# Packed 64x64 score blocks, row 1's projections ahead of row 0's chain, and two-bank exponentials in a decoder layer

## The diff under test

It has three parts.

1. In the first attention the causal matrix is cut into 64x64 blocks, of which 10 of 16 are kept instead of three 128x128 tiles. The blocks of two heads with the same row half are packed into five banks, so there are 40 softplus of 512 columns per row in place of 48, the silu of a head is 1280 columns wide in place of 1536, and a threshold 320 in place of 384. Each pair of heads takes 14 score matmuls of 256 columns in place of 6 of 512, and a head takes seven value matmuls of 256 columns in place of three of 512. The mask becomes two selections on half of the partitions each. V1 gets a third slot, whose projection starts at token 64.
2. Iteration 0 has its own order, FIRST: the projections of row 1 come ahead of the rest of row 0's chain on TensorE, VectorE and ScalarE, and GpSimd and the DMA queue split and stack row 1's keys and queries ahead of row 0's cross-attention work.
3. For the last row an exponential covers two banks (1024 columns), alternating between the pairs SS and ZM.

```diff
@@ -64,12 +64,16 @@
...
 AHEAD = 3
-NAT_AT = {6: 0, 8: 1}
-NZ = 3 * NH
+NAT_AT = {5: 0, 7: 1}
+QB = 64
+HEAD = 5 * BR * QB
+NZ = 5 * NH // 2
+GZ = 10
 NX = KV * NT
...
 BETWEEN = ("m", "x0", "up7", "av0", "m", "h7", "av1", "x1", "m", "av2", "up8", "exp", "copy", "h8", "nat", "x1d", "norm", "down8", "x2", "m", "ctxT", "s", "ln3", "x2d", "m", "y1", "s", "x3", "s", "n1", "x3d", "m", "x4", "n2", "s", "m", "s", "s", "keys", "x4d", "s", "x5", "n3", "xb", "m", "p1", "s", "x5d", "n4", "m", "x6", "x6d", "s", "m", "x7", "x7d", "s", "m", "s", "p2", "out3")
+FIRST = ("x0", "av0", "x1", "av1", "x1d", "av2", "copy", "x2", "x2d", "x3", "x3d", "exp", "keys", "x4", "x4d", "nat", "x5", "x5d", "x6", "x6d", "x7", "x7d", "norm", "ctxT", "y1", "n1", "n2", "xb", "n3", "p1", "n4", "p2")
 S2_EARLY = 2 * BETWEEN.count("s")
@@ -114,6 +118,11 @@
...
+
+def head_at(p):
+
+    return p // 4 * 4 + (0, 2, 1, 3)[p % 4]
@@ -271,7 +280,8 @@
...
         AV2 = ZMA[:, 1:3, :]
-        S = [bank(f"S{i}") for i in range(2)]
+        SS = ctx.enter_context(nc.psum_tensor("SS", [P, 2, 512], F32))
+        S = (SS[:, 0, :], SS[:, 1, :])
         MISC = bank("MISC")
@@ -421,9 +431,12 @@
...
                     store(i - 3)
+                if i == 0:
+                    stack_keys1(1)
+                    stack_queries1(1)
                 if i < B:
                     write_queries2(i)
-                if i + 1 < B:
+                if 1 <= i < B - 1:
                     stack_queries1(i + 1)
@@ -530,22 +544,25 @@
...
-                pool.wait_ge(sem["zsp"], at("zsp", b, 3 * h + 3))
-                for j in (0, 2):
-                    v = PRB[:, h % 8, j, :, :]
-                    last = pool.affine_select(out=v, in_=v, compare_op=ALU.is_ge, fill=0.0, base=0,
-                                              pattern=[[0, BR], [1, P]], channel_multiplier=-1)
-                last.then_inc(sem["masked"], 1)
+                pool.wait_ge(sem["zsp"], at("zsp", b, 5 * (h // 2) + (5 if h % 2 else 3)))
+                for r, done in ((0, "top_masked"), (1, "masked")):
+                    own = PRB[half(r), head_at(h) % 8, 256 * r:256 * r + 512].rearrange("p (u b t) -> p u b t", u=2, b=BR)
+                    pool.affine_select(out=own, in_=own, compare_op=ALU.is_ge, fill=0.0, base=0,
+                                       pattern=[[0, 2 * BR], [1, QB]], channel_multiplier=-1).then_inc(sem[done], 1)
+                    pool.wait_ge(sem[done], at(done, b, h + 1))
...
                 rsqrt(b, OST[:, 2, :], OST[:, 1, :], None, "on_var", "on_rstd")
+                pool.wait_ge(sem["on_rstd"], at("on_rstd", b, 1))
                 masked(0)
                 rsqrt(b, OST[:, 4, :], OST[:, 3, :], D * 1e-6, "on_ms", "on_r")
+                pool.wait_ge(sem["on_r"], at("on_r", b, 1))
                 for h in range(1, 4):
...
                 pool.tensor_tensor(LM[:, 1, :], INVE[:], LM[:, 0, :], ALU.pow).then_inc(sem["lexp"], 1)
+                pool.wait_ge(sem["lexp"], at("lexp", b, 1))
@@ -593,21 +611,27 @@
...
                     rsqrt(i - 3, LST3[:, 3, :], LST3[:, 2, :], None, "ln3_var", "ln3_rstd")
+                if i == 0:
+                    for br in range(BR):
+                        rotate_queries(1, br)
+                    split_keys(1)
+                    split_queries(1)
                 if i < B:
...
                     add_bias(i + 1)
+                if 1 <= i < B - 1:
                     rotate_queries(i + 1, 0)
...
                     split_queries2(i)
-                if i + 1 < B:
+                if 1 <= i < B - 1:
                     rotate_queries(i + 1, 2)
...
                     scale_context(i)
-                if i + 1 < B:
+                if 1 <= i < B - 1:
                     split_queries(i + 1)
@@ -645,14 +669,18 @@
...
                 def softplus(u):
+                    h, k = u // 5 * 2, u % 5
+                    slot = head_at(h) % 8
+                    src, dst = Z[u % 3][:], PRB[:, slot + k // 3 * 2, (0, 768)[k % 3 % 2]:(512, HEAD)[k % 3 % 2]]
+                    if k == 2:
+                        src, dst = src.rearrange("p (h c) -> p h c", h=2), PRB[:, slot:slot + 3:2, 512:768]
                     act.wait_ge(sem["z"], at("z", b, u + 1))
-                    act.activation(PRB[:, (u // 3) % 8, u % 3, :, :].rearrange("p b t -> p (b t)"),
-                                   Z[u % 3][:], ACT.Softplus, scale=ZSCALE).then_inc(sem["zsp"], 1)
+                    act.activation(dst, src, ACT.Softplus, scale=ZSCALE).then_inc(sem["zsp"], 1)
...
                         act.wait_ge(sem["av1"], at("av1", b, g - 1))
-                    for u in range(12 * g, 12 * g + 12):
+                    for u in range(GZ * g, GZ * g + GZ):
                         softplus(u)
@@ -661,7 +689,7 @@
...
                         act.wait_ge(sem["masked"], at("masked", b, h + 1))
-                        v = PRB[:, h % 8, :, :, :].rearrange("p j b t -> p (j b t)")
+                        v = PRB[:, head_at(h) % 8, :]
                         act.activation(v, v, ACT.Silu, scale=GATE).then_inc(sem["gated"], 1)
@@ -708,6 +736,16 @@
...
                 n = P if (u % (NX // 2)) // 4 < NT - 1 else LAST
+                if b == B - 1:
+                    if u % 2 == 0:
+                        act.wait_ge(sem["s"], at("s", b, u + 2))
+                        if u >= 8:
+                            act.wait_ge(sem["av2"], at("av2", b, u // 4 - 1))
+                        act.activation(PR2[0:n, u % 8:u % 8 + 2, :], (SS, ZM)[u // 2 % 2][0:n, :, :], ACT.Exp
+                                       ).then_inc(sem["sexp"], 2)
+                    if u == NX // 2 + 3:
+                        copy_values(b, 0)
+                    return
                 act.wait_ge(sem["s"], at("s", b, u + 1))
@@ -883,25 +921,41 @@
...
+                def block_scores(u, h, rows, cols, keys, block):
+
+                    r, n = half(h % 2), h // 2
+                    q = QS1[r, n, :].rearrange("p (h b t) -> p h b t", h=TH, b=BR)
+                    return pe.matmul(Z[u % 3][rows, cols:cols + BR * QB], KS1[r, n, keys],
+                                     q[:, block // 2, :, QB * (block % 2):QB * (block % 2) + QB],
+                                     start=True, stop=True)
+
                 def scores(u):
-                    h, j = u // 3, u % 3
-                    keys, queries = (0, 0, 1)[j], (0, 1, 1)[j]
+                    h, k = head_at(u // 5 * 2), u % 5
                     if u >= 3:
                         pe.wait_ge(sem["zsp"], at("zsp", b, u - 2))
-                    last = pe.matmul(Z[u % 3][:], KS1[half(h % 2), h // 2, ts(keys)],
-                                     QS1[half(h % 2), h // 2, queries * 512:(queries + 1) * 512],
-                                     start=True, stop=True)
+                    if k in (0, 3):
+                        h += k // 3 * 2
+                        for cols, block in ((0, (0, 3)), (256, (2, 3))):
+                            for r in range(2):
+                                keys = ((0, 128), (128, 192))[cols // 256][r]
+                                last = block_scores(u, h, half(r), cols, slice(keys, keys + QB), block[r])
+                    elif k in (1, 4):
+                        for c in range(2):
+                            last = block_scores(u, h + k // 4 * 2, slice(0, P), 256 * c, slice(0, P), 2 + c)
+                    else:
+                        for c in range(2):
+                            last = block_scores(u, h + 2 * c, slice(0, P), 256 * c, slice(0, P), 1)
                     last.then_inc(sem["z"], 1)
...
                     if g < NH // 4 - 1:
-                        scores(12 * g + 12 + n)
+                        scores(GZ * (g + 1) + n)
...
                 for g in range(NH // 4):
-                    for n in range(AHEAD if g else 0, 12):
+                    for n in range(AHEAD if g else 0, GZ):
                         if g >= 2 and n in NAT_AT:
                             rows_of_heads(b, g - 2, NAT_AT[n])
-                        scores(12 * g + n)
+                        scores(GZ * g + n)
                     experts = list(WINDOW[g].values()) if b >= 3 else []
@@ -947,13 +1001,25 @@
...
                         pe.wait_ge(sem["o2_sb"], at("o2_sb", b - 3, 2))
-                for h in range(4 * g, 4 * g + 4):
-                    c = 32 * (h % 4)
-                    last = pe.matmul((M, ACC, ACC)[j][c:c + DH + 1, :], V1[:, (0, 0, 1)[j], h, :],
-                                     PRB[:, h % 8, j, :, :].rearrange("p b t -> p (b t)"),
-                                     start=j < 2, stop=j != 1)
                 if j == 2:
-                    last.then_inc(sem["av1"], 1)
+                    pe.wait_ge(sem["av1_top"], at("av1_top", b, g + 1))
+                for part in ((("U0", 0, 0), ("U4", 0, 1)), (("U1", None, 0), ("U2", None, 0), ("U3", None, 0)),
+                             (("U4", 1, 1), ("U0", 1, 2)))[j]:
```

(55 more changed lines are left out.)

## The computation

```python
# first attention: 16 heads of width 8, 4 branches, T = 256
scores = einsum('bhtd,bhsd->bhts', q, k) * 8 ** -0.5
w = softplus(scores / sqrt(key_self)[:, :, None, :])
w = where(tril(ones((T, T), bool)), w, 0.0)
w = w * sigmoid(pi / sqrt(3) * w)
w = where(w < sinks, 0.0, w)
total = sum(w, -1, keepdims=True) + sinks + 1e-06
out = einsum('bhts,bhsd->bhtd', w / total, v) + sinks / total * v_null
# cross attention: 8 key heads, 2 query heads to each, S = 1601
attn = softmax(einsum('bhgnd,bhsd->bhgns', q2, k2), -1)
out2 = einsum('bhgns,bhsd->bhgnd', attn, v2)
```

## The kernel as it stood

| | us |
|---|---|
| median of 3 runs | 1836.06 (1829.33 to 1848.23) |
| the profiled execution's own time | 1817.46 |
| its span | 1815.7 |
| TensorE busy | 1322.6 (73%) |
| VectorE busy | 1247.5 (69%) |
| ScalarE busy | 1034.2 (57%) |
| GpSimd busy | 484.5 (27%) |
| share of the chain of waits: TensorE, VectorE, ScalarE | 41%, 20%, 9% |

### Its profile

One profiled execution on the slowest core, in us unless ns is written; L12 is line 12 of the kernel. 1 busy time (PEld: TensorE's weight loads), 2 busy tenths in 40 slices (PEclk: granted clock), 3 DMA queues, 4 the chain that ended last, 5 costly groups with the idle time before them and its releaser, 6 DMA issues.

```text
span 1815.7 us, 20538 instructions
## 1 busy us (share of the span) xinstructions
PE 1322.6 (73%) x7309; PEld 541.4 (30%) x7309; DVE 1247.5 (69%) x2222; ACT 1034.2 (57%) x1621; POOL 484.5 (27%) x574
## 2 busy tenths in 40 slices
PE   3265276557886888689869886888778864787778
PEld 1012013112222532244214521452145110142157
DVE  5284077968788887788778887988788763842033
ACT  0471381075577657874677577756775662644631
POOL 5244241333404331431324232324232110000000
PEclk9966567556896898789977998799869995996999
DMA  5100210120012001200120012001200000000000
GB/s 175 42 1 11 93 32 1 67 71 0 24 55 59 1 8 74 57 3 5 66 61 11 1 63 63 17 1 55 63 20 1 8 32 17 1 1 5 1 1 6
DMA packets 35398, 57.65 MB, mean 32 GB/s; under 512 B 2984, under 2 KB 27056, under 8 KB 33376
## 3 DMA queue, kind: packets, MB, share of 16 engines
q1 hardware_dynamic: 35296, 56.35, 9.6%
HBM read 42.78 MB, written 13.57 MB: 31 GB/s over the span
## 4 chain that ended last, share of the span: by engine, by line
PE 41%; DVE 20%; ACT 9%; issue 6%; POOL 2%; DMA 1%; SPq 0%; ACTq 0%; POOLq 0%; DVEq 0%
PE ZMA L1088 11%; PE S L1075 7%; DVE PRB L1432 6%; PE S L1015 6%; ACT PRB L714 4%; DVE PRB L1516 4%; PE ZMA L952 2%; PE MISC L1042 2%; PE ZP L1064 2%; ACT PRB L649 2%; PE ZMA L806 2%; PE ZMA L1064 1%; PE S L1009 1%; PE MISC L806 1%; DMA m_scr<-MT 1%
## 5 line engine op out<-in xcount | busy, mean ns | idle before, releaser
L714 ACT ACTIVATE PRB<-S 128x512 f32<-128x512 f32 (+1 forms) x832 | 454.9, 596 | 252.0 <-PE S L1075 251.5
L1432 DVE SCALAR_TENSOR_TENSOR PRB<-PRB,SINKS 128x384 f32<-128x384 f32 x512 | 313.0, 678 | 122.2 <-ACT PRB L665 122.0
L1516 DVE TENSOR_REDUCE PRB<-ZP 128x2 f32<-128x802 f32 x296 | 292.3, 988 | 94.1 <-PE ZP L1064 93.9
L1075 PE MATMUL S<-QS,KS 64*128 64x512 bf16 (+1 forms) x832 | 261.2, 408 | 109.6 <-ACT PRB L714 68.6
L536 POOL TENSOR_SCALAR_AFFINE_SELECT PRB<-PRB 128x512 f32<-128x512 f32 x256 | 182.4, 745 | 255.3 <-ACT PRB L649 255.1
L1516 DVE TENSOR_REDUCE PRB<-ZMA 128x2 f32<-128x802 f32 x216 | 213.4, 988 | 43.8 <-PE ZMA L1064 43.2
L1088 PE MATMUL ZMA<-PRB,V 128*9 128x512 f32 (+1 forms) x1664 | 233.7, 639 | 0.0
L891 PE MATMUL ZP<-QS,KS 64*128 64x512 bf16 x256 | 126.7, 554 | 115.9 <-ACT PRB L649 64.6
L649 ACT ACTIVATE PRB<-ZP 128x512 f32<-128x512 f32 x256 | 142.3, 625 | 93.4 <-PE ZP L891 84.5
L665 ACT ACTIVATE PRB<-PRB 128x1536 f32<-128x1536 f32 x128 | 181.3, 1473 | 0.3
L1075 PEld LDWEIGHTS S<-QS,KS 64*128 64x128 f16 (+1 forms) x832 | 66.1, 96 | 303.6 <-ACT PRB L714 244.8
(11 more groups left out here) (236 smaller groups left out, 1765.4 us busy)
## 6 DMA issues: line engine op xcount, KB each, us to landing
QS<-q_scr SPq DMA_DIRECT2D x32, 384.0 KB
CIN<-in_ctx_t SPq DMA_DIRECT2D x8, 768.0 KB
q_scr<-PRB SPq DMA_DIRECT2D x8, 768.0 KB, 3.5
KS<-k_scr SPq DMA_DIRECT2D x16, 312.0 KB
k_scr<-KT SPq DMA_DIRECT2D x8, 416.0 KB, 4.4
KS<-k_scr SPq DMA_DIRECT2D x16, 208.0 KB
KS<-k_scr SPq DMA_DIRECT2D x32, 96.0 KB
KS<-k_scr SPq DMA_DIRECT2D x16, 104.0 KB
```

The lines of the kernel that those rows point to most:

```text
L714: act.activation(PR2[0:n, u % 8, :], S[u % 2][0:n, :], ACT.Exp).then_inc(sem["sexp"], 1)
L1075: pe.matmul(S[u % 2][0:n, :], KS2[half(kv % 2), b % 2, kv // 2, n4 * P:n4 * P + n], QS2[half(kv % 2), b % 2, kv // 2, :, :].rearrange("p g ...
L1432: ins = dve.scalar_tensor_tensor(out=v, in0=v, scalar=SINKS[:, NH * br + h:NH * br + h + 1], in1=v, op0=ALU.is_ge, op1=ALU.mult)
L1516: dve.tensor_reduce(out=MPAIR.rearrange("p t (r x) c -> p t r x c", r=2)[:, t, :, 2 * n + g, c], in_=bank2[:, :, 0:MCOLS], axis=AX.X, op=A ...
```

## Timing with the edit

Faster: a run takes 3.8% less time than it did.

The kernel with all three parts takes 1755.99 us (median of 4 runs, 1749.0 to 1763.08) against 1832.69 us of the kernel before in the same comparison (1813.76 to 1848.23). The ratio is 0.9615, with a 95% interval from 0.9526 to 0.9704: 70.6 us less by the ratio, 76.7 us by the medians. The two profiled executions, whose spans are 1815.7 and 1760.5 us, differ by 55.2 us.

| event, us from the start | before | after | gained so far |
|---|---|---|---|
| first softplus of row 1 | 215.14 | 195.59 | 19.6 |
| ScalarE's copy of row 2's transposed inputs, after the first attention of row 1 | 282.42 | 261.10 | 21.3 |
| first exponential of the last row | 1650.50 | 1626.79 | 23.7 |
| ScalarE's last copy of the last row's values | 1738.39 | 1684.44 | 54.0 |
| end | 1815.7 | 1760.5 | 55.2 |

The account below looks back on a forecast made before the run. It took ScalarE to bound rows 0 to 2, a chain through thresholds, experts and value products rows 3 to 7, and waits elsewhere. Savings of 18, 5, 15 and 18 us, less 6 for collisions, gave 1786 us (1755 to 1815).

Parts of the forecast that it names:

- the three places: Where the change acts: first attention (18 us in rows 0 to 2, 5 us in 3 to 7), between rows 0 and 1, last row.
- the terms of the sum: Savings of 18 us (rows 0 to 2), 5 (rows 3 to 7), 15 (row 1's start), 18 (last row), less 6 for collisions.
- The removed wait for row 1's stacks: Between rows 0 and 1: ScalarE's 23.75 us idle should go with row 1's projections first, 15 us saved on balance.
- Row 0's chain: Between rows 0 and 1: its copies, which ScalarE finishes beforehand, come some 8 us later, reducing the saving to 15 us.
- the last row: Last row's exponentials: scores run ahead over two pairs of banks, a group of four takes 2.1 us, not 2.86; 18 us saved.
- ScalarE's saving in rows 0 to 2: First attention, bound by ScalarE: shorter softplus and silu take off 7 us per row, about 6 after TensorE waits; 18 us.
- Rows 3 to 7: First attention there: thresholds and ScalarE's pieces give about 2.5 us per row, value columns take 1.5 back; 5 us in all.
- a threshold: Rows 3 to 7, in the chain of waits: eight take 4.23 us, and each becomes about 0.07 us shorter.
- the value products: Rows 3 to 7, on the chain: a sixth more value columns take about 1.5 us per row back.
- The rival to the other side: TensorE, rows 3 to 7: small matmuls cost as much as 512-column ones, 80 us added, ending at 1865 us; slower chance 0.05.

## Afterwards

### Why the time came out as it did

**The main cause.** The last row's exponentials are the largest part. With them alone, over two pairs of banks, the kernel took 1793.1 us against 1833.9 (ratio 0.9746, 0.9680 to 0.9812); the stage from the first exponential of the last row to its last copy took 57.4 us in place of the 87.9 to 107.4 us of three profiles with the old loop. The extra banks do it, not the width named in the change: with four banks and exponentials still one bank wide the stage took 57.0 us, and with the wide exponential over the old two banks 90.6 us and the whole kernel 1.0001 of before. With two banks a score must wait for the exponential two before it, and four exponentials of 2.16 us came every 2.86 us at TensorE's upper clock (2.4 GHz) and every 4.14 us at the lower one (1.2 GHz). ScalarE's waits in the stage fell from 30.6 us to 4.4 us with four banks and exponentials one bank wide, and the granted clock, 0.50 at first, was 0.99 after 5 us. By the 2.86 us, 26 groups of four would take an estimated 74 us with two banks at the upper clock throughout: so running ahead is worth some 17 us of the gain, and the clock the rest, some 13 us in the one profile and 33 in another. What makes the clock rise stays open.

**The second and third parts.** The packed blocks alone gave a ratio of 0.9824 (1802.2 us), the new order of iteration 0 alone 0.9893 (1817.1 us). The product of the three ratios is 0.947 and the measured one 0.9615 (0.9526 to 0.9704). With the intervals of the three, about 0.7% each, the runs leave open whether they overlap. The profiles, one of each kernel, say that the blocks do: alone they were 24.5 us ahead of the kernel before at the first exponential of the last row, and all three parts together were 23.7 us ahead there, 19.6 us of it gained before row 1 began. With all three parts the stages between the attentions of rows 2 to 6 and the next were 8.8 us longer than before in sum (TensorE's mean granted clock in them was 0.92 to 0.98), with the blocks alone 2.7 us shorter (0.94 to 1.00). No run combined two of the parts.

**What the prediction had right.** It forecast 1786 us, 50 us less, in a range from 1755 to 1815. The direction and the three places were right. That 1756.0 lies in the range is in part luck: it is 1 us inside, the four runs (1749.0 to 1763.1) lie on both sides of the end, and the terms of the sum were off to both sides. The removed wait for row 1's stacks was to save 15 us; row 1 began 19.6 us earlier with all three parts, and 18.6 us with the new order alone, all of it still there at row 2. Row 0's chain, which was to come 8 us later, came 4.2 us later with all three parts (ScalarE's table load at 194.30 in place of 190.10) and 5.1 us with the order alone.

**The step that was mis-sized most: the last row.** It put the last row at 18 us, from 2.86 to 2.1 us in each of 26 groups of four. The stage lost 30.2 us in the pair of profiles. The period of 2.1 us was about right for the upper clock (1.97 us on average after), but the prediction took 2.86 us for all of the old stage, although its first 36 us, at a granted clock of 0.50, went by 4.14 us: the nearly nine groups in them cost an estimated 11 us more than at 2.86. It also took the profile of before for a typical one. In three profiles of the old loop the stage took 87.9, 95.9 and 107.4 us, with the granted clock at the lower level for 36, 65 and nearly all 107 us; in the three profiles with four banks, 57.0 to 57.7 us. The profiled execution of before (1817.46 us) is near the low end of the runs in the comparison (1813.76 to 1848.23 us). That is one reason why the runs gained 70 to 77 us where the pair of profiles shows 55; how much of the difference it is was not measured.

The Trainium skill, in "TensorE: Matmul & The Clock Gate" (Part 1: The HAM clock gate), says that the slower clock is the default and that activity releases it. The trace agrees on the two levels, a granted clock of 0.50 in the first 36 us of the old stage and of 0.98 behind them, but this rule does not tell when: in another profile TensorE was busy for 89.8 of 107 us at a mean clock of 0.53.

The Trainium skill, in "ScalarE: Activation LUTs" (What ACT_TABLE_LOAD costs), gives an activation with immediate scale and bias 186 ns beside its time per column, and an overlap of about 93 ns between activations back to back. By these figures 52 fewer exponentials would save ScalarE an estimated 4.8 us. The traces show less: half as many exponentials over the same four banks made ScalarE's busy time in the stage 50.8 us in place of 52.6, its waits were 6.8 us in place of 4.4, and the stage took 57.4 us in place of 57.0.

**The step that failed in kind: ScalarE's saving in rows 0 to 2.** The prediction let 6 us of ScalarE's 7 us per row reach the end, 18 us for three rows. With all three parts row 0's attention ended 2.4 us earlier, and those of rows 1 and 2 became 1.8 and 3.6 us shorter: 7.8 us. With the blocks alone row 3 began 4.0 us earlier. In the trace of all three parts, row 2, at a mean granted clock of 0.55, shows where the saving went. The value products of a group took 5.52 us in 56 matmuls in place of 4.05 in 24, TensorE then waited 2.60 us (0.38 before) for VectorE's result ahead of the transposes, the scores behind them came later, and ScalarE waited 3.45 us for these and 2.05 us in the next group. In row 1 ScalarE waited another 2.09 us for a mask: GpSimd squares the context ahead of the mask of the ninth head, and that context had not landed until 228.35 us, now that the attention ran 20 us earlier.

**Rows 3 to 7.** The prediction put these at 5 us in all. The blocks alone shortened the attentions of rows 3 to 5 by 4.3, 3.1 and 6.1 us and that of row 6 by nothing. With all three parts, those of rows 3 to 6 became 1.4, 1.5, 3.0 and 2.2 us shorter. From the start of row 3 to the first exponential of the last row, the blocks alone gained 20.4 us and all three parts 1.0 us, as the stages between and behind the attentions were longer than before. So the term's size stays open, and moves with the clock. Of its pieces, a threshold became 0.04 us shorter and not 0.07 (636 ns in place of 678), and the value products cost 0.7 us per group more, 2.7 us per row, and not 1.5.

**The rival to the other side** was that a 256-column matmul costs what a 512-column one does. At the upper clock, the 56 value matmuls of a group took 3.44 us and 24 of the old ones 2.76: 61 ns each against 115. They cost 0.7 us per group more than before, and 1.5 us at the lower clock of row 2, not over 2 us.

### What to carry to other kernels

Where two engines hand banks back and forth, look at the pair of waits in one period: where each engine waited for the other in every turn, as here, a second pair of banks took the waits away and a wider instruction did not. A saving on the busiest-looking engine of a stage reaches the end only as far as the engines that feed it have time to spare at the clock of that stage. Before pricing a stage, look at the granted clock in it: a stage that can run at either level has two prices, and one profile shows one mix of them.

### What was unexpected of the hardware

With the same instructions in the last row's stage, the old loop ran at a granted clock of 0.50 for 36 us and then 0.98 in one execution, and at a mean of 0.53 over 107 us in another. With 104 more matmuls, whose result nobody uses, the stage took 82.4 us in the one profile of that run, less than the 87.9 us of the shortest of three profiles without them.

Exponentials of 512 columns over four banks started 0.48 to 0.49 us apart, though one alone takes 0.60 us; one of 1024 columns takes 1.02 us and starts every 0.90 to 0.92 us.
